# Deep attention stages: casts over both halves at once, the scaling on another engine, and the uses of the work bank spread over the steps

## The edit

ScalarE casts the high parts of queries and keys with one instruction over 128 partitions for each half, where it took two of 64, and VectorE subtracts with one where it took two. The combined tiles `highs` and `lows` replace `queries` and `queries_b`; five transfers for each job, where there were two, bring the parts to the partitions where the products want them. GpSimd multiplies the output by the reciprocal (it was VectorE), the reciprocal is taken in two halves in two steps, and `recip` has two buffers. The uses of the work bank go to other steps and other places within a step, TensorE makes the value products of one key tile in every step where it made those of two in every second, the cast and the save come ahead of the step's exponential on ScalarE, and there are four buffers of queries and keys and five of exponentials, where there were three and four. What is computed stays the same.

```diff
...
-    BUFS, RING, P_RING = 3, 3, 4
+    BUFS, RING, P_RING = 4, 3, 5
     N = JOBS * QB
     LAG = QB + 3
-    ROWS_AT, SPLIT_AT, VALUES_AT, OUT_AT = 1, (3, 4), (5, 6), (0, 2)
-    SAVE_AT, SUMS_AT = 2, 4
-    LAST = N + LAG + QB
+    ROWS_AT, SPLIT_AT, VALUES_AT = (0, 0), ((1, 1), (3, 1)), (7, 2)
+    SUMS_AT, OUT_AT, SCALE_AT = (5, 1), ((7, 1), (0, 2)), 4
+    LAST = N + 4 * QB
...
-        queries = [st.sb(f"queries{k}", [P, SEQ], F32R) for k in range(BUFS)]
+        highs = [st.sb(f"highs{k}", [P, SEQ], F32R) for k in range(BUFS)]
         keys = [st.sb(f"keys{k}", [P, SEQ], F32R) for k in range(BUFS)]
-        queries_b = [st.sb(f"queries_b{k}", [P, SEQ], F32R) for k in range(BUFS)]
+        lows = [st.sb(f"lows{k}", [P, SEQ], F32R) for k in range(BUFS)]
         keys_b = [st.sb(f"keys_b{k}", [P, SEQ], F32R) for k in range(BUFS)]
...
+        recip = [st.sb(f"recip{k}", [P, HALF]) for k in range(2)]
         out_pair = [st.sb(f"out_pair{k}", [P, SEQ]) for k in range(2)]
         acc_cols = st.sb("acc_cols", [P, TOKENS])
...
+        def sums_at(step, place):
+
+            n, i = divmod(step, QB)
+            return [n - 2] if (i, place) == SUMS_AT and 2 <= n < JOBS + 2 else []
+
+        def out_at(step, place):
+
+            found = []
+            for c in range(2):
+                p, rest = divmod(step - OUT_AT[c][0] - QB * (4 + (c if OUT_AT[1][0] < OUT_AT[0][0] else 0)), 2 * QB)
+                if rest == 0 and place == OUT_AT[c][1] and 0 <= p < JOBS // 2:
+                    found.append((p, c))
+            return found
...
-            def repeat_highs(n):
+            def place_parts(n):
 
                 k = n % BUFS
-                sp.wait_ge(rounded, 4 * (n + 1))
-                sp.dma_start(keys[k][low, :].bitcast(F32), keys[k][high, :].bitcast(F32)).then_inc(keys_in, 16)
-                sp.dma_start(queries_b[k][high, :].bitcast(F32), queries[k][low, :].bitcast(F32)).then_inc(queries_in, 16)
+                sp.wait_ge(rounded, 2 * (n + 1))
+                for tile in (keys, keys_b):
+                    sp.dma_start(tile[k][low, :].bitcast(F32), highs[k][high, :].bitcast(F32)).then_inc(keys_in, 16)
+                sp.wait_ge(lows_done, 2 * (n + 1))
+                sp.dma_start(keys_b[k][high, :].bitcast(F32), lows[k][high, :].bitcast(F32)).then_inc(lows_in, 16)
+                sp.wait_ge(keys_in, 16 * (3 * n + 2))
+                sp.dma_start(highs[k][D:D + 1, :].bitcast(F32), keys[k][D + 1:D + 2, :].bitcast(F32)).then_inc(keys_in, 16)
+                sp.wait_ge(lows_in, 16 * (2 * n + 1))
+                sp.dma_start(lows[k][high, :].bitcast(F32), highs[k][low, :].bitcast(F32)).then_inc(lows_in, 16)
 
             def rows_of(n):
 
                 sp.wait_ge(rows_copied, n + 1)
-                sp.dma_start(queries_b[n % BUFS][0:1, :].bitcast(F32), max_rows[n % 2][:, :]).then_inc(rows_in, 16)
-
-            repeat_highs(0)
-            sp.wait_ge(rows_set, 3 * BUFS)
+                sp.dma_start(highs[n % BUFS][D:D + 1, :].bitcast(F32), max_rows[n % 2][:, :]).then_inc(rows_in, 16)
+
+            sp.wait_ge(rows_set, 2 * BUFS)
+            place_parts(0)
             for n in range(JOBS):
                 if n + 1 < JOBS:
-                    repeat_highs(n + 1)
+                    place_parts(n + 1)
                 rows_of(n)
...
+            def scale_out(m, after):
+
+                p, e = divmod(m, 2)
+                pool.wait_ge(recip_done, 2 * (m + 1))
+                pool.wait_ge(saved, m + 1)
+                pool.wait_ge(summed, after)
+                if p >= 2:
+                    pool.wait_ge(out_done, 2 * (p - 1))
+                for c in range(2):
+                    if m or c:
+                        pool.wait_ge(scaled, 2 * m + c)
+                    part = slice(c * D, (c + 1) * D)
+                    nc.gpsimd.tensor_tensor(out_pair[p % 2][e * D:(e + 1) * D, half(c)], out_raw[m % 2][part, :],
+                                            recip[m % 2][part, :], ALU.mult).then_inc(scaled, 1)
+
             for s in range(N):
                 n, i = divmod(s, QB)
                 if i == 0:
@@ -998,8 +1038,13 @@
                     pool.wait_ge(sums_done, n - 1)
                 if i > 1:
                     pool.wait_ge(summed, (QB - 1) * n + i - 1)
+                if i == SCALE_AT + 1 and n:
+                    pool.wait_ge(scaled, 2 * n)
                 first = probs[:, (s - 1) % P_RING, :] if i == 1 else prob_sum[n % 2][:, :]
                 nc.gpsimd.tensor_tensor(prob_sum[n % 2][:, :], first, probs[:, s % P_RING, :], ALU.add).then_inc(summed, 1)
+                if i == SCALE_AT and n:
+                    scale_out(n - 1, (QB - 1) * n + i)
+            scale_out(JOBS - 1, (QB - 1) * JOBS)
...
                 if j == 0:
-                    pe.wait_ge(rounded, 4 * (n + 1))
-                    pe.wait_ge(lows_done, 4 * (n + 1))
-                    pe.wait_ge(keys_in, 16 * (n + 1))
+                    pe.wait_ge(rounded, 2 * (n + 1))
+                    pe.wait_ge(keys_in, 16 * 3 * (n + 1))
...
-                    pe.wait_ge(queries_in, 16 * (n + 1))
+                    pe.wait_ge(lows_done, 2 * (n + 1))
+                    pe.wait_ge(lows_in, 16 * 2 * (n + 1))
                     pe.wait_ge(rows_in, 16 * (n + 1))
                 wait_for_slot(pe, score_place(s))
                 at = slots[:, score_place(s) % RING, :, :]
                 for c in range(2):
-                    nc.tensor.matmul(at[:, c, :], keys[k][:, j * P:(j + 1) * P], queries[k][:, half(c)],
+                    nc.tensor.matmul(at[:, c, :], keys[k][:, j * P:(j + 1) * P], highs[k][:, half(c)],
                                      start=True, stop=False)
                 for c in range(2):
-                    last = nc.tensor.matmul(at[:, c, :], keys_b[k][:, j * P:(j + 1) * P], queries_b[k][:, half(c)],
+                    last = nc.tensor.matmul(at[:, c, :], keys_b[k][:, j * P:(j + 1) * P], lows[k][:, half(c)],
                                             start=False, stop=True)
                 last.then_inc(scores_filled, 1)
 
...
+                if n % GROUP == 0:
+                    pe.wait_ge(v_copied, QB * g + j + 1)
                 if j == 0:
-                    pe.wait_ge(v_copied, QB * (g + 1))
                     if n:
                         pe.wait_ge(saved, n)
                 at = (n % GROUP) * D if V_WIDE > D else 0
...
 
-                take_work((recip_done, m + 1))
+                take_work((recip_done, 2 * m + 2))
...
             pe.wait_ge(ones_set, 1)
+            def between(step, place):
+
+                for p, c in out_at(step, place):
+                    project_out(p, c)
+                for m in sums_at(step, place):
+                    sums(m)
+                for n in rows_at(step, place):
+                    turn_max(n)
+                for n, c in split_at(step, place):
+                    project(n, c)
+                for x in values_at(step, place):
+                    project_values(x)
+
             for step in range(LAST):
-                n, i = divmod(step, QB)
                 s = step - LAG
                 if step < N:
                     max_slot(step)
-                if s >= 0 and s % 2 == 0:
-                    for v in (s - 4, s - 3):
-                        if 0 <= v < N:
-                            value_products(v)
-                if s >= QB and s % QB == SUMS_AT:
-                    sums(s // QB - 1)
+                between(step, 0)
+                v = s - 3
+                if 0 <= v < N:
+                    value_products(v)
+                between(step, 1)
                 if 0 <= s < N:
                     score_slot(s)
-                if i == ROWS_AT and 1 <= n <= JOBS:
-                    turn_max(n - 1)
-                if i in SPLIT_AT and n + 1 < JOBS:
-                    project(n + 1, SPLIT_AT.index(i))
-                for x in value_tiles(step):
-                    project_values(x)
-                if i in OUT_AT and n >= 4 and n % 2 == 0:
-                    project_out((n - 4) // 2, OUT_AT.index(i))
+                between(step, 2)
...
             def round_high(n, c):
 
                 act.wait_ge(projected, 2 * n + c + 1)
-                k = n % BUFS
-                nc.scalar.activation(queries[k][low, half(c)], work[low, :], ACT.Copy).then_inc(rounded, 1)
-                nc.scalar.activation(keys[k][high, half(c)], work[high, :], ACT.Copy).then_inc(rounded, 1)
+                nc.scalar.activation(highs[n % BUFS][:, half(c)], work[:, :], ACT.Copy).then_inc(rounded, 1)
...
+                between(step, 0)
+                if s % QB == 2 and QB <= s < N + QB:
+                    save(s // QB - 1)
+                between(step, 1)
                 if 0 <= s < N:
                     act.wait_ge(scores_filled, s + 1)
                     if s >= P_RING:
                         free_probs(s - P_RING)
```

(106 more changed lines are left out.)

5 lines of the change are left out of this document (2 added, 3 removed).

## The program it belongs to

```python
q = einsum('bnd,hde->bhne', x, Wq) * scale
k = einsum('bmd,hde->bhme', x, Wk)
v = einsum('bmd,hde->bhme', x, Wv)
attn = softmax(einsum('bhne,bhme->bhnm', q, k), axis=-1)
out = einsum('bhnm,bhme->bnhe', attn, v)      # 64 wide per head
out = concat_heads(out) @ Wp + bp
```

## Baseline

| what | before |
| --- | --- |
| time, median of 3 runs | 3304.0 us |
| time of the profiled execution | 3306.5 us |
| its span | 3304.9 us |
| TensorE (PE) matmul busy | 2475.9 us (75%) |
| VectorE (DVE) busy | 1850.6 us (56%) |
| ScalarE (ACT) busy | 1181.1 us (36%) |
| GpSimd (POOL) busy | 1102.0 us (33%) |
| value products, first to last start | 1278.6 to 3071.1 us, both stages |
| one addition of exponentials on GpSimd | 2408 ns, 7 in a job |
| reciprocal, one in a job, on VectorE | 3357 ns |
| scaling of 64x512, two in a job, on VectorE | 2160 ns |
| subtraction of 64x512, four in a job, on VectorE | 684 and 695 ns |

### Profiler output for the unedited kernel

The page is one execution under the profiler, slowest core; times in us unless marked ns, Lnnn a source line. Parts: engine busy times, 40 slices in busy tenths (PEclk is TensorE's granted clock), DMA queues, the critical chain, the costliest instruction groups (busy, mean ns, idle before and its releaser), DMA issues. The chain is left out here.

```text
span 3304.9 us, 36780 instructions
## 1 busy us (share of the span) xinstructions
PE 2475.9 (75%) x12877; PEld 1413.1 (43%) x12877; DVE 1850.6 (56%) x2504; ACT 1181.1 (36%) x1924; POOL 1102.0 (33%) x676
## 2 busy tenths in 40 slices
PE   4788876599955717877874895887788878787597
PEld 2333334466644604433432782443343434343344
DVE  6888843555532236666664554666656666665311
ACT  1566651466711203333321222333333333333221
POOL 2000000444422233555553001555545454555200
PEclk7999995666767958989986896999989989999798
DMA  2011103100013711000000002000000000000100
GB/s 49 13 20 16 16 3 100 50 26 26 19 51 106 212 25 26 20 14 20 20 7 2 25 15 45 13 20 13 19 14 20 17 16 13 20 20 7 37 0 13
DMA packets 84452, 96.37 MB, mean 29 GB/s; under 512 B 21019, under 2 KB 66148, under 8 KB 84308
## 3 DMA queue, kind: packets, MB, share of 16 engines
q1 hardware_dynamic: 71108, 78.07, 9.2%
q0 software_dynamic: 3888, 8.86, 0.9%
q10 hardware_dynamic: 9312, 7.54, 0.8%
HBM read 45.46 MB, written 16.78 MB: 19 GB/s over the span
## 5 line engine op out<-in xcount | busy, mean ns | idle before, releaser
L1002 POOL TENSOR_TENSOR L_attn_prob_sum<-L_attn_prob_sum,L_attn_probs 128x1024 f32<-128x1024 f32 x288 | 693.5, 2408 | 552.7 <-ACT L_attn_probs L1173 533.8
L1173 ACT ACTIVATE L_attn_probs<-L_attn_slots 128x1024 f32<-128x1024 f32 x384 | 392.6, 1025 | 912.6 <-PE L_attn_slots L1042 885.6
L1236 DVE TENSOR_REDUCE L_attn_neg_max<-L_attn_slots 128x1 fp32r<-128x1024 f32 x384 | 466.8, 1222 | 112.6 <-PE L_attn_slots L1025 106.8
L1057 PE MATMUL L_attn_outs<-L_attn_probs,L_attn_values 128*64 128x512 f32 x1536 | 396.1, 639 | 1.9 <-ACT L_attn_out_raw L1156 1.5
L1025 PE MATMUL L_attn_slots<-L_attn_keys,L_attn_queries 128*128 128x512 f32 x768 | 351.2, 543 | 9.5 <-DMA L_attn_keys<-L_attn_keys 9.1
L1039 PE MATMUL L_attn_slots<-L_attn_queries,L_attn_keys 128*128 128x512 f32 x768 | 278.0, 445 | 100.3 <-DVE L_attn_neg_max L1236 94.4
L811 DVE TENSOR_REDUCE L_attn_part_max<-L_attn_slots 128x2 f32<-128x1024 f32 x256 | 311.4, 1223 | 71.3 <-PE L_attn_slots L616 69.0
L765 ACT ACTIVATE L_attn_probs<-L_attn_slots 128x1024 f32<-128x1024 f32 x256 | 247.6, 1026 | 163.6 <-PE L_attn_slots L616 163.6
L1039 PEld LDWEIGHTS L_attn_slots<-L_attn_queries,L_attn_keys 128*128 128x128 f32 x768 | 136.6, 201 | 289.9 <-issue 136.9
L1042 PE MATMUL L_attn_slots<-L_attn_queries_b,L_attn_keys_b 128*128 128x512 f32 x768 | 255.3, 415 | 0.0
L205 POOL MEMSET L_norm_power<- 128x16 f32 x8 | 0.9, 113 | 750.4 <-POOLq L80 747.3
(11 more groups left out here) (298 smaller groups left out, 3869.7 us busy)
## 6 DMA issues: line engine op xcount, KB each, us to landing
L_attn_keys<-L_attn_keys SPq DMA_DIRECT2D x48, 256.0 KB, 3.1
L_attn_queries_b<-L_attn_queries SPq DMA_DIRECT2D x48, 256.0 KB, 3.7
L_experts_up<-L_ffn_routed_gate_w SPq DMA_DIRECT2D x48, 128.0 KB
L_experts_up<-L_ffn_routed_up_w SPq DMA_DIRECT2D x48, 128.0 KB
L_experts_down<-L_ffn_routed_down_w SPq DMA_DIRECT2D x48, 128.0 KB
L_attn_keys<-L_stack_k SPq DMA_DIRECT2D x32, 128.0 KB
L_attn_queries<-L_stack_q SPq DMA_DIRECT2D x32, 128.0 KB
L_sorted_x<-L_router_zeros SPq DMA_DIRECT2D x1, 3072.0 KB
```

Source lines behind the costliest of these rows:

```text
L1002: nc.gpsimd.tensor_tensor(prob_sum[n % 2][:, :], first, probs[:, s % P_RING, :], ALU.add).then_inc(summed, 1)
L1057: last = nc.tensor.matmul(outs[c * D:(c + 1) * D, :], values[g % 2][:, j, at:at + D], probs[:, v % P_RING, half(c)], start=j == 0, stop=j ...
L1173: nc.scalar.activation(probs[:, s % P_RING, :], slots[:, score_place(s) % RING, :, :], ACT.Exp, scale=scale).then_inc(exp_done, 1)
L1236: nc.vector.tensor_reduce(neg_max[n % 2][:, i:i + 1], slots[:, max_place(step) % RING, :, :], AX.XY, ALU.max, negate=True).then_inc(maxed, 1)
```

## On the chip

Faster: a run takes 10.2% less time than it did.

The change made the kernel faster: 2968.04 us (median of 4 runs, 2957.26 to 2969.08) against 3304.1 us (4 runs, 3297.48 to 3304.73), a ratio of 0.898 with a 95% interval of 0.8956 to 0.9003, or 336 us less.

The account below looks back on a forecast made before the run. The prediction took TensorE, working in program order, to bound both stages. It summed 297.5 (waits) + 62 (clock) - 90 (prices) - 10 (stage starts) = 260 us less, giving 3045 us, between 2965 and 3160 us.

Parts of the forecast that it names:

- What bounds the kernel: Both attention stages: TensorE, with matmuls busy 81.67 of 100 us at a granted clock of 0.92; the rest mostly waiting.
- The three waits, 297.5 us: TensorE over 48 jobs: 94.4 us for row maxima, 70.2 for the second subtraction, 132.9 for scaled output, all attacked.
- The clock, 62 us: TensorE in both stages: lower clock after long waits costs 1.3 us a job, counted as 62 us gained.
- The price of 90 us: TensorE: changing between value and score products every step, plus remaining waits for maxima and bank, about 1.9 us a job.
- The start of the stages, 10 us longer: Start of each stage: the longer chain of transfers delays it, about 10 us together.
- GpSimd with two more products: GpSimd: two half-column products, about 1.2 us each, make about 19 us of a job lasting about 28; does not bind.
- The strongest way to the other side: Five queued transfers land after the next job's maxima are due, holding TensorE over 7 us a job: about 3340 us.

## Afterwards

### Why the prediction was right, and where it was off

**The main cause.** TensorE makes its work in program order and stood behind VectorE; the change took those waits away, and the clock they cost came back. In the two attention stages TensorE's idle time fell from 329.9 to 64.2 us, which is 265.7 of the 319.2 us that the stages lost. That the length and place of VectorE's work count, and not their amount, is shown by two kernels. With the scaling put back on VectorE as one block behind the reciprocal the kernel took 3105.3 us, 136 us more in the stages; with the same two products on VectorE in two separate steps it took 2962.8 us, as fast as the change (2968.0) with VectorE busier (69.9 us of 100 instead of 59.3). With only the uses of the work bank put back in their old steps, so that the output projection again follows right behind the scaling, it took 3099.9 us, 121 us more in the stages.

**What bounds the kernel: right.** The prediction read from a window of layer 3 that TensorE, at 82 us busy of 100 and a clock of 0.92, is the bound and that the rest is waiting. After the change the same stretch has 99 us busy at a clock of 1.00.

**The three waits, 297.5 us: right.** Waits of 94.4 us for row maxima, 70.2 us for the second subtraction and 132.9 us for the scaled output are now 0, 3.3 and 12.5 us, 281.7 us less.

**The clock, 62 us: too small.** The prediction priced a lower clock behind a 5.54 us wait at 1.3 us a job from one place in layer 3. With the value products again two tiles in a step, as before, and all else as changed, TensorE's busy time in the stages is 1175.8 us where it was 1286.0: the same matmuls take 110.2 us less, at a clock of 0.94 and 0.98 instead of 0.89 and 0.90. The size fits the clock. With its two levels, 1.2 and 2.4 GHz, these means stand for some 334 us at the lower level before and some 84 us in that kernel, 250 us less; matmuls that filled all of it would gain half, 125 us, by this estimate. The Trainium skill, TensorE: Matmul & The Clock Gate, section What's actually happening, says that the default state is throttled and that activity releases the throttle. The trace agrees: eight value matmuls took 3.20 us behind that wait and 1.94 us a few microseconds later.

**The price of 90 us: too large.** It stood for a product type that changes every step and for waits for maxima and bank that would remain, 1.9 us a job. The change of product type was real: with the value tiles back in pairs TensorE's busy time was 56.7 us less, the stages were 48.8 us shorter and the kernel took 2930.1 us. So this part of the change costs about 49 us, and the gain is that of the others. Of the waits, none for maxima remained; before the turned maxima TensorE waits some 0.2 to 0.5 us a job for the bank, 11.1 us in all, which was 0 before. All waits other than the three grew by 16.0 us together.

**The start of the stages, 10 us longer: wrong, as it left the whole casts out.** More transfers do make the first maxima wait longer for a transfer, 6.8 us instead of 4.5 us in each stage. But the first score slot, which is in the same step in both kernels, starts 33.2 and 35.1 us after the stage's first projection where it was 33.1 and 38.6 us: 3.4 us less in both stages together. With casts and subtractions split again it starts after 39.7 and 43.4 us, 11.4 us more than before the change, near the 10 us of the forecast; making them whole takes off 14.9 us, and that the prediction did not count.

**GpSimd with two more products: right.** The prediction gave 1.2 us for each and about 19 us of a job; the trace has 1.27 us, and it is busy 74 of 100 us in the middle of layer 3 with TensorE at 99. It holds TensorE only at the ends of the stages, for 25.1 us.

**The strongest way to the other side, the chain of five transfers landing late: did not happen.** The four large ones took 2.8 to 4.2 us each to land and the small one 1.7 us, the parts were there before the next job's maxima in the steady part, and those matmuls waited 13.6 us for a transfer in both stages together, at their starts. The 3340 us given for this case set 7 us a job, 336 us, against the three waits alone; against the whole forecast gain of 260 us it would have been 3380 us.

**The sum.** 297.5 + 62 - 90 - 10 gave 260 us. Measured in the same terms the stages have 281.7 us of the three waits, 110.2 us of clock, 56.7 us paid for the changing product type and 16.0 us for other waits, those at the starts among them: 281.7 + 110.2 - 56.7 - 16.0 = 319.2 us. A further 17 us of the 336 lie outside the stages, where no code changed, and belong to none of the prediction's steps. The steps that failed are the clock (62 for 110), the prices (90 and 10 for 73 together) and the sign of the start. Clock and prices erred in the same direction, by 48 and 27 us; with the 17 us from outside and 16 us of the three waits that stayed, the gain came out 77 us larger than forecast. The mechanism was right, but that the range still held the time, by 3 us, is luck.

**What stays open.** How the 319 us divide among the parts depends on the order in which they are undone, since the block on VectorE and the old places make TensorE wait at the same point (136 and 121 us alone, 155 us together). The effects of the fourth buffer of queries and keys, of the fifth of exponentials, of the reciprocal in two halves and of the save ahead of the exponential were not taken by themselves. Nor was the block on VectorE moved whole to another step, which would tell its length from its place.

### What to carry to other kernels

When an engine works in program order, look for the longest single piece of work on the engine that feeds it, and compare it with the slack between a result and its use. Splitting the piece, or moving its halves to light steps, can be worth as much as moving it to another engine: here two products in two steps on VectorE equalled the same two on GpSimd. A use that depends on a long chain (sum, reciprocal, scaling) belongs a full round later, but that helps in full only when the chain no longer holds up the other work: moved alone it gave 82 of 319 us. Undo each part of a change that worked, and undo parts together too; one of these parts was a loss of 49 us in the new order, while in the old order it filled a microsecond between two projections.

### What the runs showed of the hardware

**The same product on VectorE took 2.32 us and 0.69 us.** In the kernel with spread scaling the product of 64x512 that starts at 2262.48 takes 2.32 us while GpSimd adds from 2261.86 for 2.39 us, and ends 0.55 us after that addition; the one at 2268.52, with GpSimd idle, takes 0.69 us. Over the kernel before such a product took 684 to 2760 ns. So of a block of two products that took 4.46 us in the kernel before, only about 1.4 us (an estimate, twice 0.69) was work of its own. The Trainium skill, SBUF — State Buffer, section Who interferes with whom, says that a VectorE instruction with two SBUF inputs contends with a GpSimd instruction that reads SBUF; the traces agree, by 2.32 us against 0.69 us. The reductions and the reciprocal, which read PSUM, kept their times beside GpSimd's additions (1.16 to 1.23 us, and 1.69 to 1.76 us for half, over the whole changed kernel).

**Product groups have a price of their own when they alternate.** A group of value matmuls for one key tile took 1.01 us up to the next matmul, two together 1.87 us.

**The clock recovered entirely where waits became short.** From 2000 us to 2500 us the changed kernel shows a granted clock of 1.00 in every window of 100 us, 2.4 GHz throughout, where the kernel before had 0.90 to 0.93 from 2100 to 2500 us.
